# Experts: the tokens' weights as rows loaded from DRAM in place of a product with three bf16 parts

## What was changed

The routing weights stay f32. Four f32 transposes turn them into rows [17, 512]; SyncE stores these rows in a DRAM tensor, and for each step loads one row of it to all 128 partitions, into one of six buffers. The second product of VectorE reads the row there and not a PSUM bank. The `spread` product, the split into three bf16 parts, and the one-hot matrix are gone. The turned weights and the six buffers lie in the room of the keys (`kT`), which is free at that time.

```diff
     def scale_weights(self, link):
         vector, E = self.nc.vector, E_ALL - 1
         link(vector.tensor_scalar(self.wsum, self.wsum, ROUTE_SCALE, None, ALU.mult))
-        link(vector.tensor_tensor(self.weight[:, :, 0:E], self.weight[:, :, 0:E],
-                                  self.wsum.unsqueeze(2).to_broadcast([P, HT, E]), ALU.mult))
-
-    def split_first(self, link):
-        vector = self.nc.vector
-        link(vector.tensor_copy(self.split[:, :, 0:E_ALL], self.weight))
-        link(vector.tensor_tensor(self.left, self.weight, self.split[:, :, 0:E_ALL], ALU.subtract))
-
-    def split_others(self, link):
-        vector = self.nc.vector
-        second = self.split[:, :, E_ALL:2 * E_ALL]
-        link(vector.tensor_copy(second, self.left))
-        vector.tensor_tensor(self.split[:, :, 2 * E_ALL:3 * E_ALL], self.left, second, ALU.subtract
-                             ).then_inc(self.split_ready, 1)
-
-    def turn(self, pe, bank, identb):
-        pe.wait_ge(self.split_ready, self.no + 1)
+        vector.tensor_tensor(self.weight[:, :, 0:E], self.weight[:, :, 0:E],
+                             self.wsum.unsqueeze(2).to_broadcast([P, HT, E]), ALU.mult).then_inc(self.weight_ready, 1)
+
+    def turn(self, pe, bank, ident):
+        pe.wait_ge(self.weight_ready, self.no + 1)
         for t in range(HT):
-            mm = pe.transpose(bank.bitcast(BF16)[:, t * P:(t + 1) * P], self.split[:, t, :], identb[:, :])
-        mm.then_inc(self.split_turned, 1)
+            mm = pe.transpose(bank[0:E_ALL, t * P:(t + 1) * P], self.weight[:, t, :], ident[:, :])
+        mm.then_inc(self.weight_turned, 1)
 
     def keep_turned(self, dve, bank):
-        dve.wait_ge(self.split_turned, self.no + 1)
-        self.nc.vector.tensor_copy(self.splitT, bank.bitcast(BF16)[:, 0:BANK]).then_inc(self.split_kept, 1)
+        dve.wait_ge(self.weight_turned, self.no + 1)
+        self.nc.vector.tensor_copy(self.weightT, bank[0:E_ALL, :]).then_inc(self.weight_kept, 1)
+
+    def store(self, sp, rows, stored):
+        sp.wait_ge(self.weight_kept, self.no + 1)
+        sp.dma_start(rows[self.no, :, :], self.weightT).then_inc(stored, 16)
...
-        self.splitT = g["last"].w1[:, 0:BANK // 2].bitcast(BF16)
+        self.weightT = [g["kT"][0:E_ALL, 5, 2 * BANK * (3 + i):2 * BANK * (4 + i)].bitcast(F32) for i in range(2)]
+        self.rows = g["rows"]
...
+            route.store(sp, early.rows, early.stored)
...
                     pe.wait_ge(early.w_kept, 1)
-                    route.turn(pe, ps[2], g["identb"])
+                    route.turn(pe, ps[2], ident)
...
+        rowed = [g["kT"][:, 4, 2 * BANK * i:2 * BANK * (i + 1)].bitcast(F32) for i in range(ROWED)]
...
+            def load_row(n):
+
+
+                if n == 0:
+                    sp.wait_ge(early.stored, 16)
+                if n == E_ALL:
+                    sp.wait_ge(early.stored, 32)
+                wait(sp, hw_ready, n - ROWED + 1)
+                sp.dma_start(rowed[n % ROWED], early.rows[half(n), expert(n), :].partition_broadcast(P)
+                             ).then_inc(row_in[n % ROWED], 16)
+
+            load_row(0)
             load(1)
             load(2)
+            load_row(1)
             ahead.load_small(sp, a)
-            for e in range(3, E_ALL):
-                sp.wait_ge(w_turned, e - 2)
-                load(e)
+            for n in range(2, STEPS):
+                if n == 15:
+                    route.store(sp, early.rows, early.stored)
+                if n + 1 < E_ALL:
+                    sp.wait_ge(w_turned, n - 1)
+                    load(n + 1)
+                load_row(n)
...
-            def spread(n):
-                wait(pe, hw_ready, n)
-                if n == E_ALL:
-                    pe.wait_ge(route.split_kept, route.no + 1)
-                pe.matmul(ps[6][:, :], early.pick[:, expert(n):expert(n) + 1].to_broadcast([P, P]),
-                          early.splitT if half(n) == 0 else splitT[:, :], start=True, stop=True).then_inc(spread_ready, 1)
-
             def down(n):
...
-                if n == 14:
-                    route.turn(pe, ps[1], identb)
+                if n == 12:
+                    route.turn(pe, ps[1], ident)
...
             for n in range(STEPS):
                 gate_up(n)
-                spread(n)
                 if n < E:
...
-                dve.wait_ge(spread_ready, n + 1)
+                dve.wait_ge(row_in[n % ROWED], 16 * (n // ROWED + 1))
                 wait(dve, down_done, n - 1)
-                nc.vector.tensor_tensor(hw[:, n % 2, :], h[:, n % 2, :], ps[6][:, :], ALU.mult).then_inc(hw_ready, 1)
+                nc.vector.tensor_tensor(hw[:, n % 2, :], h[:, n % 2, :], rowed[n % ROWED], ALU.mult).then_inc(hw_ready, 1)
...
+        g["rows"] = nc.dram_tensor("weight_rows", (2, E_ALL, BANK), F32, kind="Internal").ap()
```

More of the change, by code:

```diff
@@ L51 @@
 ROUTE_SCALE = 2.826
-ROUTE_PARTS = 3
 def half_of(t, half):
@@ L113, with __init__ @@
 class Route:
-    ROOM = HT * (3 * (E_ALL - 1) + TOPK + 2 * E_ALL + 1) + HT * P // 2
-    SIGNALS = ("made", "logits_ready", "prob_ready", "split_ready", "split_turned", "split_kept")
-    def __init__(self, nc, signals, no, norm, splitT, room):
+    ROOM = HT * (3 * (E_ALL - 1) + TOPK + E_ALL + 1)
+    SIGNALS = ("made", "logits_ready", "prob_ready", "weight_ready", "weight_turned", "weight_kept")
+    def __init__(self, nc, signals, no, norm, weightT, room):
         E = E_ALL - 1
-        self.nc, self.no, self.norm, self.splitT = nc, no, norm, splitT
+        self.nc, self.no, self.norm, self.weightT = nc, no, norm, weightT
         at = 0
@@ L130, in __init__ @@
         self.prob, self.sel, self.rest, self.top = take(E), take(E), take(E), take(TOPK)
-        self.weight, self.left = take(E_ALL), take(E_ALL)
+        self.weight = take(E_ALL)
         self.wsum = take(1).rearrange("p t o -> p (t o)")
-        self.split = room[:, at:at + HT * P // 2].bitcast(BF16).rearrange("p (t e) -> p t e", t=HT)
-        self.made, self.logits_ready, self.prob_ready, self.split_ready, self.split_turned, self.split_kept = signals
+        (self.made, self.logits_ready, self.prob_ready, self.weight_ready, self.weight_turned,
+         self.weight_kept) = signals
     def clear(self):
-        self.nc.gpsimd.memset(self.split, 0.0).then_inc(self.made, 1)
         self.nc.gpsimd.memset(self.weight, 1.0).then_inc(self.made, 1)
@@ L169, in pick_weights @@
         link(vector.tensor_tensor(self.rest, self.rest, self.sel, ALU.not_equal))
-        dve.wait_ge(self.made, 2 * self.no + 2)
+        dve.wait_ge(self.made, self.no + 1)
         link(vector.tensor_tensor(self.weight[:, :, 0:E], self.prob, self.rest, ALU.mult))
@@ L214, in __init__ @@
         self.routerT = ctx.enter_context(nc.sbuf_tensor("e_routerT", [P, E_ALL - 1], F32))
-        self.pick = ctx.enter_context(nc.sbuf_tensor("e_pick", [P, E_ALL], BF16))
         self.xnT = g["on"][:, :, :, :].rearrange("p t h d -> p (t h d)")
@@ L218, in __init__ @@
         self.wT = g["last"].w2
-        self.splitT = g["last"].w1[:, 0:BANK // 2].bitcast(BF16)
+        self.weightT = [g["kT"][0:E_ALL, 5, 2 * BANK * (3 + i):2 * BANK * (4 + i)].bitcast(F32) for i in range(2)]
+        self.rows = g["rows"]
         self.w_in = ctx.enter_context(nc.semaphore("e_w_in"))
         self.small_in = ctx.enter_context(nc.semaphore("e_small_in"))
-        self.pick_made = ctx.enter_context(nc.semaphore("e_pick_made"))
+        self.stored = ctx.enter_context(nc.semaphore("e_stored"))
         self.w_turned = ctx.enter_context(nc.semaphore("e_w_turned"))
@@ L232, in load @@
             sp.dma_start(self.w_nat[:, j, :], a[name][0, :, :]).then_inc(self.w_in, 16)
[L234 to L241, removed]
 def turned_context(g, c, tile=None, rows=P):
@@ L305, in cross_attention_0 @@
                         room[:, 0:HalfNorm.ROOM])
-        route = Route(nc, g["route_signals"], 0, norm, early.splitT,
+        route = Route(nc, g["route_signals"], 0, norm, early.weightT[0],
                       room[:, HalfNorm.ROOM:HalfNorm.ROOM + Route.ROOM])
@@ L412, in _ @@
                                         channel_multiplier=1).then_inc(ident_made, 1)
-            early.make_pick(nc, link)
             route.clear()
@@ L673, in beside @@
                     route.scale_weights(link)
[L674 to L677, removed]
                 if t == ST - 1 and gi == 6:
@@ L963, in experts @@
     STEPS = 2 * E_ALL
+    ROWED = 6
     with ExitStack() as ctx:
@@ L974, in experts @@
         w_nat = sb("m_w", [P, 2, 3, D])
-        splitT = sb("m_splitT", [P, BANK], BF16)
+        rowed = [g["kT"][:, 4, 2 * BANK * i:2 * BANK * (i + 1)].bitcast(F32) for i in range(ROWED)]
         room = sb("m_room", [P, 2 * HalfNorm.ROOM + Route.ROOM])
@@ L983, in experts @@
                         room[:, 0:HalfNorm.ROOM])
-        route = Route(nc, g["route_signals"], 1, norm, splitT[:, :], room[:, 2 * HalfNorm.ROOM:])
```

(7 more changed lines are left out.)

## What the kernel has to compute

```python
scores = sigmoid(x @ gate_w.T)                       # 16 experts per token
_, inds = top_k(scores + expert_bias, 8)
selected = take(scores, inds); selected = selected / selected.sum() * 2.826
combine = one_hot(inds) * selected                   # a weight per token and expert, 0 if not chosen
h = silu(x @ w_gate[e].T) * (x @ w_up[e].T)          # for each of 16 experts
y = sum_e combine[:, e] * (h @ w_down[e].T)  +  shared expert (weight 1)
```

## The kernel as it stood

| | |
|---|---|
| median of 3 runs | 1446.15 us |
| the profiled execution | 1446.94 us, span 1445.2 us |
| PE busy | 1397.8 us (97%) |
| DVE busy | 1193.2 us (83%) |
| ACT busy | 1074.8 us (74%) |
| experts, from first to last spread weight load | 260.6 to 365.3 us |
| 300 to 315 us, first half | PE 14.95 us busy, DVE 7.54, ACT 4.95, DMA 0.14, clock 1.00 |
| 315 to 330 us, second half | PE 14.95 us busy, DVE 9.06, ACT 3.43, DMA 0.00, clock 1.00 |
| spread product, 128x512 bf16 | 379 ns each |

### Profiler output for the unedited kernel

One profiled execution on the slowest core, in us unless ns is written; L12 is line 12 of the kernel. 1 busy time (PEld: TensorE's weight loads), 2 busy tenths in 40 slices (PEclk: granted clock), 3 DMA queues, 4 the chain that ended last, 5 costly groups with the idle time before them and its releaser, 6 DMA issues. The chain is left out here.

```text
span 1445.2 us, 32822 instructions
## 1 busy us (share of the span) xinstructions
PE 1397.8 (97%) x13744; PEld 582.4 (40%) x13750; DVE 1193.2 (83%) x1612; ACT 1074.8 (74%) x1897; POOL 103.0 (7%) x230
## 2 busy tenths in 40 slices
PE   8999999999997999999999999999999999999987
PEld 4678779444453222223222222232222322222244
DVE  5666576456688999999999999999999999999026
ACT  3222122432575999999999999999999999999972
POOL 0000000100585000000000000000000000000010
PEclk9999999999997999999999999999999999999998
DMA  8523300210000000000000000000000000000000
GB/s 261 218 92 125 149 1 2 64 33 0 2 3 15 6 1 2 2 2 1 2 2 2 1 2 2 2 1 2 2 2 1 2 2 2 2 2 2 2 1 15
DMA packets 23902, 37.07 MB, mean 26 GB/s; under 512 B 4493, under 2 KB 21450, under 8 KB 22986
## 3 DMA queue, kind: packets, MB, share of 16 engines
q1 hardware_dynamic: 23754, 34.97, 7.0%
HBM read 34.44 MB, written 0.52 MB: 24 GB/s over the span
## 5 line engine op out<-in xcount | busy, mean ns | idle before, releaser
L1773 ACT ACTIVATE probs<-banks 128x512 f32<-128x512 f32 (+1 forms) x1632 | 876.4, 633 | 30.3 <-PE banks L1673 24.7
L1815 DVE TENSOR_REDUCE x_cmax<-banks 128x2 f32<-128x986 f32 x780 | 859.4, 1175 | 11.5 <-PE banks L1688 9.9
L1706 PE MATMUL banks<-probs,v_nat 128*9 128x256 f32 x6464 | 511.4, 383 | 2.9 <-ACT probs L1773 0.9
L1673 PE MATMUL banks<-x_qb,kT 64*128 64x512 bf16 (+1 forms) x1632 | 324.0, 379 | 3.7 <-ACT probs L1773 3.7
L1688 PE MATMUL banks<-kT,x_qa 64*128 64x493 bf16 x1560 | 300.6, 382 | 6.0 <-DVE x_cmax L1815 5.3
L1688 PEld LDWEIGHTS banks<-kT,x_qa 64*128 64x128 bf16 x1560 | 75.1, 93 | 338.5 <-DVE x_cmax L1815 264.3
L1673 PEld LDWEIGHTS banks<-x_qb,kT 64*128 64x128 bf16 (+1 forms) x1632 | 144.1, 94 | 99.8 <-ACT probs L1773 45.3
L1706 PEld LDWEIGHTS banks<-probs,v_nat 128*9 128x9 f32 x6464 | 96.9, 88 | 206.6 <-issue 180.9
L769 ACT ACTIVATE a_pr<-kT,a_nmax 128x6404 f32<-128x6404 f32 x8 | 45.1, 5641 | 134.6 <-DVE a_nmax L640 134.6
L698 DVE COPY kT<-banks 128x512 f32<-128x512 f32 (+1 forms) x104 | 69.0, 670 | 53.9 <-PE banks L501 53.8
L542 PE MATMUL banks<-kT,a_ctx 128*128 128x128 f32 (+1 forms) x816 | 109.8, 277 | 3.5 <-DVE kT L698 3.5
(11 more groups left out here) (278 smaller groups left out, 858.8 us busy)
## 6 DMA issues: line engine op xcount, KB each, us to landing
kT<-in_fside_1xSxS_dram SPq DMA_DIRECT2D x6, 3202.0 KB, 10.5
kT<-in_fside_1xSxS_dram SPq DMA_DIRECT2D x12, 512.0 KB, 5.2
a_ctx<-in_ctx_dram SPq DMA_DIRECT2D x12, 256.0 KB, 5.8
m_w<-in_L_ffn_w_gate_dram SPq DMA_DIRECT2D x15, 64.0 KB, 1.8
m_w<-in_L_ffn_w_up_dram SPq DMA_DIRECT2D x15, 64.0 KB, 2.0
m_w<-in_L_ffn_w_down_dram SPq DMA_DIRECT2D x15, 64.0 KB, 1.9
out_dram<-f_z SPq DMA_DIRECT2D x2, 256.0 KB, 2.3
x_sb<-in_x_dram SPq DMA_DIRECT2D x1, 384.0 KB, 7.0
```

Source lines behind the costliest of these rows:

```text
L1673: pe.matmul(bank[0:rows, :], kT[half, pair_of(u), kt * P:kt * P + rows], qb[half, u % 2, :], start=True, stop=True).then_inc(ring_ready, 1)
L1706: mm = pe.matmul(ps[ACC][at:at + HD + 1, first:first + n], vn[0:rows, kt, 2 * pair_of(u) + h, :], probs[0:rows, (u * KT + kt) % PB, h, fir ...
L1773: nc.scalar.activation(probs[0:rows, tile % PB, h, :], bank_of(item)[0:rows, :], ACT.Exp).then_inc(ring_done, 1)
L1815: nc.vector.tensor_reduce(cmax[:, u % 2, job // PIECES, job % PIECES, :], big[:, M_BANK + 2 * (n % 2):M_BANK + 2 * (n % 2) + 2, 0:PN], AX_ ...
```

## A guess before measuring

The prediction took TensorE to bound the experts; -7.5 (spread products) + 1.2 (start) + 0.2 (transposes) + 0.4 (given back) = -5.7 us, so 1446.15 - 5.7 = 1440.4 us, range 1437.5 to 1446.0 us.

## Measured

About level: a run takes 0.28% less time than it did.

The changed kernel takes 1442.06 us (median of 17 runs, 1438.24 to 1448.64), the kernel before 1446.1 us (17 runs, 1444.33 to 1454.59). The ratio is 0.9972 with a 95% interval of 0.9961 to 0.9983, that is 2.5 to 5.6 us less. The prediction was 1440.4 us.

The account below looks back on a forecast made before the run.

Parts of the forecast that it names:

- The gain per step: Experts' steps on TensorE: removing the spread product frees 0.22 us, its distance to the down product, not the listed 0.38 us.
- The sum: All changes in the experts and before them added up: -7.5 + 1.2 + 0.2 + 0.4 = -5.7 us.
- all 34 slots: Experts on TensorE: 34 spread products removed at 0.22 us each, 7.5 us, all on the path.
- The cost at the start: First expert: its row, issued ahead of expert 1's weights, delays them 0.5 to 1.5 us; 1.2 us with the lost slot.
- The transposes of the routing weights in f32: Transposes turning the routing weights into rows: about 0.2 us more in f32 than in bf16.
- the 0.4 us given back: Experts' steps in which VectorE has side work: being shorter, they give back about 0.4 us of the gain.
- The rival: Experts' first half: steps wait 1 us for weights or row, 17 us less 7, about 1456 us; no own chance given.
- the last step, from the experts to the whole: Whole program: the sum taken straight off the time before, 1446.15 - 5.7 = 1440.4 us.

## Looking back

### Why the prediction was right, and what it had too large

**The gain per step was right, and is the main cause of the measured outcome.** The claim was that TensorE bounds the experts and that removing the spread product frees its slot of 0.22 us, not the 0.38 us listed for it. Plain steps went from 3.12 to 2.90 us and from 2.79 to 2.57 us. With a product of the same size put back into the changed kernel, used by nobody, they took 3.12 and 2.79 us again, and the whole went from 1443.16 to 1449.61 us (medians of 10 runs each). VectorE, whose split passes went too, had no part in it.

**Not all of 34 slots were gained.** The sum took all 34 slots, 7.5 us. Steps 1 to 32 together gave 6.53 us. One step (number 7) gave nothing, 3.70 us before and 3.71 us after: ScalarE loads an activation table twice there around the routing's sigmoid, and TensorE waits for ScalarE's copy of the next weights, 0.64 us instead of 0.43.

**The cost at the start was right in cause and, in the traces, in size.** The claim was that the first row, issued ahead of the next expert's weights, delays TensorE, which already waits for them; 1.2 us were taken off, the unused slot of the first step included. Step 0, the first of the 34, went from 4.07 to 5.12 us, which with the 0.22 us of the slot is 1.27 us. With the weights issued first it took 4.22 us, without any rows 4.07 us; and with the product put back, where the clock was 1.00 throughout the wait and the row stood ahead, it still took 5.03 us. The medians of the whole are too scattered to show this 1 us: 1442.31 us without any rows against 1442.06 and 1443.16 us with them.

**The transposes of the routing weights in f32 cost what was said,** 0.2 us more than in bf16: they lengthen their step by 3.34 - 2.90 = 0.44 us, those in bf16 did so by 3.35 - 3.12 = 0.23 us.

**VectorE's side work was the wrong reason for the 0.4 us given back.** The prediction let shorter steps give back 0.4 us where VectorE has side work. No step with side work of VectorE lost its gain. What was lost lay elsewhere and came to 0.6 us: the slot of step 7 (0.22 us), the slot of the last step (0.22 us), in which TensorE already waited 0.49 us for VectorE before the change, and 0.17 us more behind the last gate product. There VectorE's second multiplication took 0.87 us instead of 0.69, for a reason that the prediction did not have: it now reads both operands from SBUF, while GpSimd works there too.

**The rival did not come.** It let each step of the first half wait 1 us for its weights or its row, as both share a queue. A row landed in 3.3 us and the weights in 2.0 to 2.1 us, VectorE waited for one late row, 0.79 us, which made no step longer, and with all rows left out no step except the first got shorter by more than 0.02 us.

**What was too large is the last step, from the experts to the whole.** The experts lost 5.3 us in the traces, near the 5.7 us of the sum, but the medians differ by 4.0 us (interval 2.5 to 5.6). The prediction let the rest of the program stand still. In the traces it did not: the last stage took 43.8 and 41.4 us in two traces of the kernel before, at a granted clock of 0.89 and 0.96 in that stage, and 43.6 and 46.8 us in two of the changed one, at 0.85 and 0.81; the keys took 87.2 and 86.9 us against 87.1 and 89.1 us. The first attention was 1.1 us shorter in both traces of the changed kernel, but not in those without rows and with the product put back, which have the changed routing too, so that this gain is chance as far as the traces show.

The executions' mean clocks, which are on record without a trace, show the lower clock as well. Seventeen of 31 executions of the kernel before had a mean granted clock of 0.991 or more, and one of 27 of the changed kernel. In the kernel before, the 8 executions at 0.989 took 1447.1 us in the median and the 17 at 0.991 or more 1445.3 us, so a difference of this size is worth about 2 us. Executions at a like clock are a little further apart than 4.0 us: at 0.990 or more 4.3 us (1445.3 us in 17 executions, 1441.0 us in 3), at 0.987 to 0.989 4.7 us (1447.2 us in 9, 1442.4 us in 18). So a lower clock goes with the changed kernel and accounts by this reckoning for a part of the 1.3 us between experts and whole. Which part of the change brings it, and what the rest is, stays open.

### What to carry to other kernels

A product that was taken off a saturated TensorE gave the distance from its start to the next one's (0.22 us), not its listed length (0.38 us), and gave nothing in the steps where another engine or a load ended last. When a load joins a queue, look at who waits at that very moment: 33 loads of 256 KB were free, and the one that stood ahead of awaited weights made its step 1 us longer, which a change of order took back (5.12 to 4.22 us for that step).

### What was not expected of the hardware

**VectorE with both operands in SBUF gets slower beside GpSimd.** With one operand in PSUM all 34 second multiplications took 686 to 689 ns, also the one that ran inside a GpSimd product. Timeline of the kernel before:

```profile
363.21 1.16 POOL L950 TENSOR_TENSOR o_nat<-probs 128x512 f32<-128x512 f32 x1
...
363.66 0.69 DVE L1173 TENSOR_TENSOR v_nat<-v_nat,banks 128x512 f32<-128x512 f32 x1
```

With both in SBUF the median was 692 ns, but the longest took 1469 ns. The line's own view (durations min/median/max), then the timeline, both of the kernel after:

```profile
L1161 DVE TENSOR_TENSOR v_nat<-v_nat,kT x34: 691/692/1469, 262.5 to 360.2; 128x512 f32<-128x512 f32 x34
```

```profile
357.08 1.15 POOL L927 TENSOR_TENSOR o_nat<-probs 128x512 f32<-128x512 f32 x1
...
357.31 1.47 DVE L1161 TENSOR_TENSOR v_nat<-v_nat,kT 128x512 f32<-128x512 f32 x1
...
359.33 1.16 POOL L929 TENSOR_TENSOR probs<-o_nat,probs 128x512 bf16<-128x512 f32 x1
...
360.17 0.87 DVE L1161 TENSOR_TENSOR v_nat<-v_nat,kT 128x512 f32<-128x512 f32 x1
...
361.09 1.13 PE L1056 MATMUL banks<-v_nat,kT 128*128 128x512 f32 x2 [0.89 <-DVE v_nat L1161]
```

The first multiplication shown begins while GpSimd's product of two SBUF tiles runs, and ends 0.78 us late; the second loses 0.18 us, and the last down product waits for it 0.89 us, where it waited 0.49 us before. Of these 0.40 us, 0.22 us are the slot of the spread product, which turned into idle time. Without any row traffic the longest still took 1470 ns, so it isn't the DMA. The Trainium skill, "SBUF — State Buffer", section "Who interferes with whom", says that VectorE with two SBUF inputs contends with a GpSimd instruction that reads SBUF, that the port pair they share is an exclusive lock, and that the order of issue decides who blocks. The trace agrees in that the late multiplication, 357.31 + 1.47 = 358.78 us, ends one plain duration of 0.69 us after 358.09 us, close to 357.08 + 1.15 = 358.23 us, the listed end of GpSimd's instruction; for the second, 360.17 + 0.87 - 0.69 = 360.35 us stands as close to 359.33 + 1.16 = 360.49 us. GpSimd is held up in turn: its cast at 358.30 us, issued while the late multiplication ran, took 0.95 us, where the same cast took 0.61 us in the kernel before.

**The clock fell at the start of the experts, and not only behind a long wait.** With the product put back, TensorE idled 1.95 us until the load of the weights had landed, and the granted clock of the 4 us from 264 us on was 0.57: two levels, 2.4 and 1.2 GHz, mixed. The step that fell into it took 4.92 us instead of 3.23, more than the 0.96 us by which the wait had lengthened the step before. But in the two traces of the changed kernel the first product of the experts already ran in part at half clock (1.78 and 1.62 us instead of 1.10), ahead of the wait for the weights and after idle times of 0.4 and 0.91 us; and with the weights issued first, where that wait was 0.16 us, the clock was 0.50 from 260 to 266 us. The Trainium skill, "TensorE: Matmul & The Clock Gate", section "What's actually happening", says that activity releases a throttle that is there by default. The traces agree in that each fall has idle time close ahead of it. Idle time of this size did not always bring one: the three traces without rows have the same 0.91 us and waits of 0.64 to 0.84 us for the weights, and stayed at a clock of 1.00.
